# LayerNorm statistics spread over the first pipeline steps, and the sum of x and bias moved from POOL to DVE

## What was changed

The prologue of DVE keeps the statistics of groups 0 and 1 and gets the sums of x and bo of these groups. In each of the steps 0, 1 and 2, behind the maxima of the scores, DVE takes the statistics of one further group and its sum. POOL's power of each follows in the same step. POOL no longer adds; its fill of `filling` and its small constants so come directly behind the first two powers. The load of bo moves ahead of the loads of groups 2 to 4.

```diff
@@ SP
-            for g in range(1, NG):
+            sp.dma_start(x_sb[:, grp(1), :], x_v[:, grp(1), :]).then_inc(x_in[1], 16)
+            sp.dma_start(bo_sb[:, :], bo.rearrange("(a d) -> a d", a=1).to_broadcast([P, D])).then_inc(bo_in, 16)
+            for g in range(2, NG):
                 sp.dma_start(x_sb[:, grp(g), :], x_v[:, grp(g), :]).then_inc(x_in[g], 16)
@@ POOL
-            for g in range(NG):
-                pool.wait_ge(ve1_done, g + 1)
-                nc.gpsimd.tensor_tensor(rstd1[:, grp(g)], ve1[:, grp(g)], neg_half[...], ALU.pow).then_inc(rstd1_done, 1)
+            rstd1_of(0)
+            rstd1_of(1)
...
-            pool.wait_ge(bo_in, 16)
-            for g in range(NG):
-                pool.wait_ge(x_in[g], 16)
-                nc.gpsimd.tensor_tensor(xbo[:, grp(g), :], x_sb[:, grp(g), :], bo_sb[...], ALU.add).then_inc(xbo_ready, 1)
...
             def step(i, p):
+                if i < NG - 2:
+                    rstd1_of(i + 2)
@@ DVE
+            def add_bias(g):
+                nc.vector.tensor_tensor(xbo[:, grp(g), :], x_sb[:, grp(g), :], bo_sb[...], ALU.add).then_inc(xbo_ready, 1)
...
             def step(i, p):
...
                     maxima(i, p, 1)
                     negate_maxima(i, p, 1, nmaxB_ready)
+                if i < NG - 2:
+                    stats1(i + 2)
+                    add_bias(i + 2)
                 if live(i - 2):
                     dve.wait_ge(rstd2_done, i - 1)
                     nc.vector.tensor_scalar(xn2[p][:, :], ...).then_inc(xn2_ready, 1)
...
             stats1(0)
             normalise1(0, 0)
             stats1(1)
             normalise1(1, 1)
-            for g in range(2, NG):
-                stats1(g)
+            dve.wait_ge(bo_in, 16)
+            add_bias(0)
+            add_bias(1)
             pipeline(step)
```

More of the change, by code:

```diff
@@ L382, in _ @@
             sp.dma_start(gate_sb[:, :], gate).then_inc(gate_in, 16)
-            sp.dma_start(bo_sb[:, :], bo.rearrange("(a d) -> a d", a=1).to_broadcast([P, D])).then_inc(bo_in, 16)
             def step(i, p):
@@ L435, in _, with rstd1_of @@
             nc.gpsimd.iota(expert_i[:, :], [[1, E]], base=0, channel_multiplier=0).then_inc(cast_ready, 1)
+            def rstd1_of(g):
+                pool.wait_ge(ve1_done, g + 1)
+                nc.gpsimd.tensor_tensor(rstd1[:, grp(g)], ve1[:, grp(g)], neg_half[:, 0:STARTS[g + 1] - STARTS[g]],
+                                        ALU.pow).then_inc(rstd1_done, 1)
             pool.wait_ge(const_ready, 1)
-            for g in range(NG):
-                pool.wait_ge(ve1_done, g + 1)
-                nc.gpsimd.tensor_tensor(rstd1[:, grp(g)], ve1[:, grp(g)], neg_half[:, 0:STARTS[g + 1] - STARTS[g]], ALU.pow).then_inc(rstd1_done, 1)
+            rstd1_of(0)
+            rstd1_of(1)
             pool.wait_ge(cast_ready, 2)
@@ L446, in _ @@
             nc.gpsimd.tensor_scalar(region_f[:, :], expert_i[:, :], float(REGION), 0.0, ALU.mult, ALU.add).then_inc(const_ready, 1)
-            pool.wait_ge(bo_in, 16)
-            for g in range(NG):
-                pool.wait_ge(x_in[g], 16)
-                nc.gpsimd.tensor_tensor(xbo[:, grp(g), :], x_sb[:, grp(g), :],
-                                        bo_sb[:, None, :].to_broadcast([P, STARTS[g + 1] - STARTS[g], D]), ALU.add).then_inc(xbo_ready, 1)
             nc.gpsimd.iota(dest_i[:, :, :], [[N * TOP_K, B], [1, TOP_K]], base=0, channel_multiplier=TOP_K).then_inc(cast_ready, 1)
@@ L630, in stats1, with group_of @@
                 nc.vector.tensor_scalar(ve1[:, grp(g)], mv1[:, grp(g), 1], LN_EPS, None, ALU.add).then_inc(ve1_done, 1)
+            def add_bias(g):
+                nc.vector.tensor_tensor(xbo[:, grp(g), :], x_sb[:, grp(g), :],
+                                        bo_sb[:, None, :].to_broadcast([P, STARTS[g + 1] - STARTS[g], D]), ALU.add).then_inc(xbo_ready, 1)
+            def group_of(b):
+                return max(g for g in range(NG) if STARTS[g] <= b)
             def normalise1(b, p):
+                dve.wait_ge(rstd1_done, group_of(b) + 1)
                 if live(b - 2):
@@ L689, in step @@
             def step(i, p):
-                if is_step(i, 1):
-                    dve.wait_ge(xbo_ready, NG)
+                if live(i - 1):
+                    dve.wait_ge(xbo_ready, group_of(i - 1) + 1)
                 if is_step(i, 2):
-                    dve.wait_ge(rstd1_done, NG)
                     dve.wait_ge(const_ready, 10)
@@ L796, in _ @@
             stats1(0)
-            dve.wait_ge(rstd1_done, 1)
             normalise1(0, 0)
             stats1(1)
-            dve.wait_ge(rstd1_done, 2)
             normalise1(1, 1)
-            for g in range(2, NG):
-                stats1(g)
+            dve.wait_ge(bo_in, 16)
+            add_bias(0)
+            add_bias(1)
             pipeline(step)
```

## What the kernel has to compute

```python
x = x + xattn(layernorm(x), ctx, Wq, Wk, Wv, Wo, bo)   # softmax(q k^T / 8) v, then @ Wo + bo
x = x + ffn(layernorm(x), gate, W1, b1, W2, b2)        # top 3 of 16 experts by softmax(x @ gate)

def layernorm(x, eps=1e-05):
    m = mean(x, axis=-1); v = var(x, axis=-1)
    return (x - m) / sqrt(v + eps)
```

## The kernel as it stood

| what | before |
| --- | --- |
| median of 3 runs | 269.44 us (269.42 to 270.31) |
| the profiled execution's own time, and its span | 270.07 us, 268.3 us |
| busy in the span: PE, DVE, ACT, POOL | 80%, 66%, 60%, 56% |
| one group of four on DVE, the last: L623, L627, L630 | 0.86, 0.38, 0.17 us |
| first four multiplications of the probabilities, L793 | 1.23, 1.58, 0.69, 0.69 us |
| first two normalisations after the prologue, L635 | 1.28, 0.34 us |
| transposition of the scaled probabilities begins, steps 0 and 1 (L893) | 19.28, 29.07 us |
| scores begin, steps 2 and 3 (L921) | 30.12, 37.54 us |

### One profiled run, no edit

The page is one execution under the profiler, slowest core; times in us unless marked ns, Lnnn a source line. Parts: engine busy times, 40 slices in busy tenths (PEclk is TensorE's granted clock), DMA queues, the critical chain, the costliest instruction groups (busy, mean ns, idle before and its releaser), DMA issues.

```text
span 268.3 us, 6239 instructions
## 1 busy us (share of the span) xinstructions
PE 214.4 (80%) x1768; PEld 181.9 (68%) x1769; DVE 177.9 (66%) x671; ACT 161.3 (60%) x610; POOL 149.7 (56%) x194
## 2 busy tenths in 40 slices
PE   7829999999999999999752209989998998997000
PEld 7617788888888888888541108979987996995000
DVE  1785878998898888998964603655564554654076
ACT  2364889988888888988721103765665675664000
POOL 2498111555555666556588710776776776777200
PEclk9998999999999999999985556999999999999755
DMA  7801598112222222301011425233332333311395
GB/s 222 219 0 53 189 349 236 44 52 83 70 81 79 82 81 69 110 22 33 20 50 40 170 81 125 87 108 92 102 108 89 106 110 89 98 49 49 90 399 168
DMA packets 32010, 28.86 MB, mean 108 GB/s; under 512 B 4208, under 2 KB 29424, under 8 KB 31600
## 3 DMA queue, kind: packets, MB, share of 16 engines
q1 hardware_dynamic: 24816, 17.12, 22.5%
q0 software_dynamic: 3728, 8.46, 8.7%
q10 hardware_dynamic: 3440, 2.97, 3.4%
HBM read 17.97 MB, written 10.57 MB: 106 GB/s over the span
## 4 chain that ended last, share of the span: by engine, by line
PE 69%; DVE 12%; DMA 6%; issue 4%; POOL 3%; ACT 2%; SPq 1%; POOLq 0%; DVEq 0%; ACTq 0%
PE s_ps L1012 11%; PE s_ps L921 6%; PE o_ps L959 5%; PE q_ps L1019 5%; PE q_ps L871 5%; PE k_ps L1019 5%; PE oT_ps L932 5%; PE k_ps L871 4%; PE v_ps L886 4%; DVE x L854 4%; PE k_ps L893 3%; PE v_ps L1024 3%; PE oT_ps L1024 3%; PE q_ps L893 2%; PE t_ps L941 2%
## 5 line engine op out<-in xcount | busy, mean ns | idle before, releaser
L518 POOL DMA_INDIRECT results<-yg,xt x64 | 61.3, 958 | 33.9 <-issue 17.1
L473 POOL DMA_INDIRECT lists<-xrow,slot x48 | 55.2, 1149 | 39.0 <-DVE xrow L669 25.4
L545 ACT ACTIVATE prob<-s_ps,nmax 128x128 f32<-128x128 f32 x128 | 45.4, 372 | 15.6 <-DVE nmax L645 15.6
L610 ACT ACTIVATE yg<-y_sb,xt 128x128 f32<-128x128 f32 x64 | 25.7, 402 | 27.7 <-DVE y_sb L840 27.7
L1012 PE MATMUL s_ps<-w_sb,hidT 128*128 x256 | 39.7, 278 | 1.5 <-ACT hidT L613 1.5
L840 DVE TENSOR_TENSOR y_sb<-s_ps,b_sb 128x128 f32<-128x128 f32 x64 | 18.7, 292 | 30.1 <-PE s_ps L1012 29.7
L1012 PEld LDWEIGHTS s_ps<-w_sb,hidT 128*128 128x128 f32 x256 | 33.9, 193 | 2.4 <-issue 2.4
L641 DVE TENSOR_REDUCE smax<-s_ps 128x4 f32<-128x512 f32 x32 | 22.8, 712 | 9.1 <-PE s_ps L921 9.1
L545 ACT ACTIVATION_READ_ACCUMULATOR prob<-s_ps,nmax 128x1 f32 x128 | 26.8, 209 | 0.0
L793 DVE TENSOR_TENSOR prob<-prob,rsum 128x512 f32<-128x512 f32 x32 | 23.6, 736 | 1.1
L845 DVE TENSOR_TENSOR hid<-q_ps,b_sb 128x256 f32<-128x256 f32 x32 | 13.6, 425 | 13.2 <-PE q_ps L1019 9.2
(11 more groups left out here) (139 smaller groups left out, 510.6 us busy)
## 6 DMA issues: line engine op xcount, KB each, us to landing
xt<-lists SPq DMA_DIRECT2D x64, 65.0 KB, 1.8
w_sb<-in_L_ffn_W SPq DMA_DIRECT2D x32, 128.0 KB, 2.5
b_sb<-in_L_ffn_b SPq DMA_DIRECT2D x1, 2048.0 KB, 7.9
prod_sb<-results SPq DMA_DIRECT2D x4, 384.0 KB, 6.3
prod_sb<-results ACTq DMA_DIRECT2D x4, 384.0 KB, 7.1
lists<-filling ACTq DMA_DIRECT2D x1, 1040.0 KB, 9.9
b_sb<-in_L_ffn_b SPq DMA_DIRECT2D x1, 1024.0 KB, 11.3
results<-yg,xt POOLq DMA_INDIRECT x64, 2.2
```

What stands on the lines that cost most here:

```text
L473: pool.indirect_dma_start(lists, bass.IndirectOffsetOnAxis(ap=slot[q][:, k:k + 1], axis=0), xrow[b % ROWS][:, k, :], None).then_inc(listed ...
L518: pool.indirect_dma_start(results, bass.IndirectOffsetOnAxis(ap=xt[j][:, DEST:DEST + 1].bitcast(I32), axis=0), yg[j][:, :], None).then_inc ...
L545: last = nc.scalar.activation(prob[p][:, g, c, :], s_ps[g][:, c, :], ACT.Exp, bias=nmax[p][:, g, c:c + 1], scale=SCALE, accum_out=psum_row ...
L610: nc.scalar.activation(yg[k][:, :], y_sb[k % 2][:, :], ACT.Copy, scale=xt[k][:, GATE:GATE + 1]).then_inc(yg_ready, 1)
```

## Expected

DVE's order sets the time until step 2, then PE without a gap: about 1.5 us gained before, 2.0 lost in step 2, sum 0.5 slower; with up to 0.8 spared, likeliest 269.6 us, 8 in 10 between 267.4 and 271.0.

## On the chip

The edit cost 1.1% of the run time.

The changed kernel took 272.25 us (median of 4 runs), the kernel before 269.69 us in the same comparison: ratio 1.011, 95% interval 1.0061 to 1.0159. Timed again later with more runs the ratio was 1.0081 (1.0053 to 1.0108). It is slower, by about 0.8 to 1.1%. The prediction was 269.6 us, at most 271.0.

What follows compares the result with a forecast made beforehand.

Steps and rivals of the forecast that it cites:

- The block in step 2 costs 2.0 us that nothing gives back: In step 2, DVE's block ahead of the normalisation PE takes up without slack: PE loses 2.0 us, never regained.
- The steps before it gain 1.5 us: Steps 0 and 1: savings of 0.5, 2.4 and 1.45 less 0.7 and 2.1 start step 2 about 1.5 us earlier.
- the negation of step 1 was to save 1.45 us: In step 1, DVE's negation of 0.17 us, lasting 1.61 us until POOL's fill ended, would save 1.45 us.
- POOL's fill, moved forward, holds DVE's first negation: Step 0: fill moves to about 10.4 to 14.0 us; first negation ends near 14.0 instead of 14.54, 0.5 saved.
- Behind step 2 nothing changes: From step 2 on PE was taken to run without a gap; the sum had no term for later steps.
- A shorter gap of PE may spare slow matmuls: PE's idle stretch in step 0 shortens, which may spare some slow matmuls behind it, up to 0.8 us.

## Afterwards

### Why the prediction was wrong

The prediction was 269.6 us, at most 271.0, with a change of less than 0.5% as the likeliest outcome; the measured time was 272.25 us. What failed is that it put everything behind step 2 at nothing, and that it credited a shorter idle stretch of PE with up to 0.8 us.

The main cause of the slower time is the block of statistics and sum (0.86, 0.38, 0.17 and 0.69 us on DVE) that was put into step 2 ahead of the second normalisation. PE waits for that normalisation without slack. It stood idle for 1.92 us there, and the step grew from 7.42 to 9.42 us. One variant had no block in step 2: the last group's went into step 1, and the one that stood there into idle time of DVE at the end of step 0. Its step 2 took 7.43 us, and the ratio to the kernel before was 0.9997 (0.9977 to 1.0017) instead of 1.0081 (1.0053 to 1.0108).

Point by point:

- *The block in step 2 costs 2.0 us that nothing gives back.* Right: 9.42 us instead of 7.42.
- *The steps before it gain 1.5 us.* Measured 0.96 in the profiled execution. Its first transfers were 0.7 us later than those of the kernel before, within the scatter of other traces with the same loads (first statistics of group 1 at 6.45 to 7.73 us). Counted from the first scores, steps 0 and 1 gained 1.68 us, close to the forecast, in part by luck. One term was too large: the negation of step 1 was to save 1.45 us, but the second maxima had run beside it, and the copy of the attention's output, which PE waits for, came only 0.87 us sooner by it. Another 0.45 us came from the clock: from the last transpositions of step 0 to the next scores it was 1.04 us before, at a granted clock of 0.50, and 0.59 now. In a second trace of the changed kernel, with a longer slow stretch, the two steps gained 0.74 us.
- *POOL's fill, moved forward, holds DVE's first negation.* Right in kind. The negation ended at 15.04 us and not near 14.0, as the fill began at 11.48 and not at 10.4: the transfers were later, and one of POOL's small constants took 0.59 us beside DVE's sum, where it had taken 0.20 before. With the fill put between POOL's first two powers, where POOL was idle, step 0 took 7.41 us instead of 9.08, so the fill took back 1.67 us of what the emptied prologue gave.
- *Behind step 2 nothing changes.* This is the step that failed: the sum had no term for it. The change also waits for the sums in every step, at the first maxima, which PE's path depends on. With the second wait the maxima began 1.28 us after the scores, without it 1.21, though DVE was idle and the sums were long there. Each step took 7.58 us instead of 7.54, and one took 7.93. From step 3 to step 15 that was 0.89 us, and 0.78 came back in the trace when the waits were left only in the steps where a group is new.
- *A shorter gap of PE may spare slow matmuls.* This failed too. The gap of step 0 shrank from 4.83 to 3.68 us, but in step 1 of the changed kernel the granted clock still stood at 0.50 (1.2 instead of 2.4 GHz) for about 3 us, and the 16 score matmuls took 1.91 us instead of 1.49. In a second trace it stood there for nearly 7 us. Only with the fill moved out of the way, when the gap was 2.01 us, did it stay at 1.00. The new gap in step 2 added a second place for this: of the five traces of kernels that have it, the clock fell behind it in two, and the step took 11.1 us instead of 9.4.

In sum, -1.68 us in steps 0 and 1, +2.0 in step 2 and +0.89 behind it make 1.2 us, and with the 0.72 at the start 1.9, against 2.0 in the spans (270.3 and 268.3 us). The timed difference does not have this scatter of one execution. The ratio of 1.0081 is 2.2 us (1.4 to 2.9), so about 1 us of it is not in the 1.2. Two slow forms of step 2 in five, at 1.65 us each, would give 0.7 of it on average. This is an estimate, as how often they come in timed executions was not measured. With the block away from step 2 and the repeated waits gone, the ratio was 0.9973 (0.9952 to 0.9994).

On TensorE's clock, the Trainium skill, page "TensorE: Matmul & The Clock Gate", section "Part 1: The HAM clock gate (the "warmup" mystery)", says of a kernel's start that the same kernel has a different number of matmuls at the slow level from run to run. The two traces of the changed kernel show the like behind an idle stretch: steps 0 and 1 took 18.46 us in one and 19.40 in the other.

### What to carry to other kernels

Work taken off a prologue has to be put where its engine waits and nobody waits for it. The engine's busy share does not show such a place, but the idle time in brackets ahead of its next instruction does: 2 us of work ahead of a result that PE takes up at once cost 2.0 us, and the same work in a gap of 2.66 us cost nothing. A wait inserted in every step was part of the cost too, though it was always satisfied; place it only where its value is new. When work is said to save its own duration, look for what already ran beside it. When one engine's work is removed, look at what moves forward into its place, here a fill that held the other engine.

### What the runs showed of the hardware

- An instruction of DVE with a second, long satisfied wait began 0.07 us later behind the event that released it (1.28 against 1.21 us from the start of the scores), with DVE idle for 0.5 us ahead of it.
- A fill of 3.54 us on POOL held a `tensor_scalar` of DVE that otherwise takes 0.17 us for up to 2.41 us, until the fill's end. In six traces with the fill behind the small constants it was held for 1.53 to 2.41 us; with the fill ahead of them it took 0.17 us.
- The granted clock fell to 0.50 for about 3 us behind a PE gap of 1.9 us in two traces and stayed at 1.00 behind the same gap in three. Behind the gap of step 0 it stood at 0.50 for 3.4 us in one trace of the changed kernel and for 6.8 us in the other.
